# Another spacing of the expert-weight split over the attention slots, and earlier first loads

**Profile.** One profiled execution on the slowest core, in us unless ns is written; L12 is line 12 of the kernel. 1 busy time (PEld: TensorE's weight loads), 2 busy tenths in 40 slices (PEclk: granted clock), 3 DMA queues, 4 the chain that ended last, 5 costly groups with the idle time before them and its releaser, 6 DMA issues.

```text
span 764.0 us, 14065 instructions
## 1 busy us (share of the span) xinstructions
PE 635.7 (83%) x4313; PEld 299.5 (39%) x4314; DVE 411.0 (54%) x765; ACT 328.4 (43%) x395; POOL 230.2 (30%) x176
## 2 busy tenths in 40 slices
PE   8597698999989999899765230599999999999992
PEld 6331132323322232233112120466666666666661
DVE  5446468675775867758393746553333333333330
ACT  2167476775766858577752000022222222222220
POOL 3323024232142413322011022333344444444331
PEclk9799799998989999899986555599999999999997
DMA  6758787785786768868766557546777777755533
GB/s 198 236 192 294 221 250 236 207 292 164 265 259 195 280 163 293 282 199 290 228 217 231 165 178 256 191 115 190 193 192 194 195 207 210 190 107 92 82 42 43
DMA packets 64436, 153.44 MB, mean 201 GB/s; under 512 B 8261, under 2 KB 13894, under 8 KB 62854
## 3 DMA queue, kind: packets, MB, share of 16 engines
q1 hardware_dynamic: 44848, 98.58, 38.9%
q0 software_dynamic: 9632, 22.55, 15.7%
q10 hardware_dynamic: 9910, 31.75, 13.4%
HBM read 92.04 MB, written 58.46 MB: 197 GB/s over the span
## 4 chain that ended last, share of the span: by engine, by line
PE 45%; DMA 28%; DVE 10%; issue 7%; POOL 4%; SPq 4%; ACT 1%; ACTq 0%; POOLq 0%; DVEq 0%
PE S L1462 16%; DMA weight_parts<-wp 10%; PE O L1483 9%; DMA q_parts<-qs 7%; PE O L1317 4%; DMA out<-yo,slot_out 4%; PE MA L1357 3%; PE S L1278 3%; DMA residual<-x 3%; PE MA L1378 2%; PE S L1449 2%; PE MC L1357 2%; DMA zl<-osum 2%; SPq L477 2%; DVE wp L876 1%
## 5 line engine op out<-in xcount | busy, mean ns | idle before, releaser
L768 ACT ACTIVATE prob<-S 128x1024 f32<-128x1024 f32 x256 | 254.0, 1024 | 134.0 <-PE S L1278 112.1
L1462 PE MATMUL S<-W,xT 128*128 x1032 | 150.1, 303 | 1.2 <-DVE xT L1218 1.2
L1317 PE MATMUL O<-prob,V 128*32 128x512 f32 x1024 | 143.6, 634 | 0.0
L1278 PE MATMUL S<-Q,K 48*128 48x512 f16 x512 | 101.5, 409 | 30.9 <-ACT prob L768 25.0
L1462 PEld LDWEIGHTS S<-W,xT 128*128 128x128 f16 x1032 | 100.2, 99 | 39.0 <-issue 1.4
L687 POOL DMA_INDIRECT out<-yo,slot_out x43 | 68.9, 1602 | 121.6 <-ACT yo L818 71.3
L1278 PEld LDWEIGHTS S<-Q,K 48*128 48x128 f16 x512 | 24.1, 94 | 175.3 <-ACT prob L768 105.6
L1483 PE MATMUL O<-W,hT 128*128 (+1 forms) x344 | 90.3, 382 | 0.9 <-DVE hT L1238 0.9
L1226 DVE SCALAR_TENSOR_TENSOR hh<-S,act 128x320 f32<-128x320 f32 x43 | 21.1, 491 | 124.7 <-PE S L1462 124.7
L878 DVE SCALAR_TENSOR_TENSOR wp<-wf,wp 128x1024 f16<-128x1024 f32 x48 | 67.9, 1414 | 1.7
L663 POOL DMA_INDIRECT xg<-tokens_normed,slot_tok x43 | 42.4, 987 | 44.5 <-PE S L1449 32.2
(11 more groups left out here) (171 smaller groups left out, 679.2 us busy)
## 6 DMA issues: line engine op xcount, KB each, us to landing
wf<-wall ACTq DMA_DIRECT2D x48, 512.0 KB, 6.2
weight_parts<-wp SPq DMA_DIRECT2D x46, 512.0 KB, 7.3
W<-weight_parts SPq DMA_DIRECT2D x10, 2048.0 KB, 10.1
K<-k_parts SPq DMA_DIRECT2D x8, 1024.0 KB, 11.2
Q<-q_parts SPq DMA_DIRECT2D x8, 1024.0 KB, 7.5
k_parts<-ks SPq DMA_DIRECT2D x24, 256.0 KB
q_parts<-qs SPq DMA_DIRECT2D x24, 256.0 KB
ctx<-ctx_in SPq DMA_DIRECT2D x8, 512.0 KB, 9.3
```

Source lines behind the costliest of these rows:

```text
L768: act.activation(prob[:, u % RING, :], S[u % 2][:, :], ACT.Exp, scale=SCALE).then_inc(g.exp, 1)
L1278: last = pe.matmul(S[u % 2][:, s * T:(s + 1) * T], K[par][r0:r0 + rows_, 2 * g4 + n, st * P:(st + 1) * P], Q[par][r0:r0 + rows_, 2 * g4 + ...
L1317: last = pe.matmul(O[g4 % 2][2 * DK * j:2 * DK * (j + 1), :], V[par][:, st, head(g4, j), :], prob[:, u % RING, (j % 2) * T:(j % 2 + 1) * T ...
L1462: last = pe.matmul(ps, xT[par][:, xp * TT + k, :], W[:, bass.ds(off + (w * WCOL + (2 * k + n) * F), F)], start=(k == 0 and (xp, w) == (0, 0)),
```

**Old kernel.**

- median of 3 runs: 766.06 us (765.71 to 769.58)
- profiled execution, its own time: 765.71 us
- its span in the profile: 764.0 us
- TensorE busy: 635.7 us (83%)
- VectorE busy: 411.0 us (54%), of it 108.2 in the split (L876 40.3, L878 67.9)
- ScalarE busy: 328.4 us (43%), of it 254.0 in the exponentials
- VectorE idle ahead of L876, waiting for stores of weight_parts: 28.4 us, 7 times
- DMA engines busy, 0 to 34 us: 71%, 217 GB/s
- DMA engines busy, 34 to 95 us: 71%, 235 GB/s
- DMA engines busy, 395 to 445 us: 60%, 193 GB/s
- start of the first and of the last of the eight ks casts (L968): 15.9 and 327.5 us

**Computes.**

```python
x = x + tanh(g_xattn[0]) * attention(layernorm(x), ctx_2048, Wq, bq, Wk, bk, Wv, bv, Wo, bo)
# attention, for each batch and head:
#   scores = einsum('bhkt,bhks->bhts', q, k) * 16 ** -0.5
#   out = Wo @ einsum('bhts,bhks->bhkt', softmax(scores), v) + bo
t = layernorm(x).reshape(2048, 512)
top_w, top_i = top_k(softmax(t @ gate_w.T), 2)          # 12 experts, two for each row
cw = scatter(top_w / sum(top_w), top_i)
out = sum over e of (silu(t @ w1[e].T) * (t @ w3[e].T)) @ w2[e].T * cw[:, e]
x = x + tanh(g_ffn[0]) * out.reshape(x.shape)
```

**Patch.** The table STEPS goes. Slot 1 now splits eight quarters, at steps 1, 3, 5, 7, 9, 11, 13 and 14, in place of seven at 4, 6, 8, 10, 12, 13 and 14. Slots 2 to 7 split four each, at 2, 7, 12 and 14; slots 6 and 7 had a fifth at step 9. Slot 8 splits ten in place of nine, with one more at step 11. Slot 9 keeps its four, and the sum stays 46. ScalarE issues the first two loads ahead of its first bias addition in slot 0, and the third and fourth at the start of its slot 1. The wait for the reads of K and Q ahead of the four loads goes.

```diff
-        STEPS = {0: (), 1: (4, 6, 8, 10, 12, 13, 14), 2: (2, 7, 12, 14),
-                 3: (2, 7, 12, 14), 4: (2, 7, 12, 14), 5: (2, 7, 12, 14),
-                 6: (2, 7, 9, 12, 14), 7: (2, 7, 9, 12, 14), 8: (0, 2, 4, 6, 7, 9, 10, 12, 13),
-                 9: (2, 2, 10, 10)}
-
         def quarters(t):
 
-            if t.i is None and t.add not in (2, 3, 4, 5):
-                steps = STEPS[t.add]
-                first = At(None, 0, sum(len(STEPS[n]) for n in range(t.add)))
+            if t.i is None and t.add == 0:
+                return []
+            first = At(t.i, 4 * t.mul, 4 * t.add)
+            if t.i is None and t.add == 1:
+                steps, first = (1, 3, 5, 7, 9, 11, 13, 14), At(None, 0, 0)
+            elif t.i is None and t.add == B:
+                steps = (0, 2, 4, 6, 7, 9, 10, 11, 12, 13)
+            elif t.i is None and t.add == B + 1:
+                steps, first = (2, 2, 10, 10), At(None, 0, QUARTERS - 6)
             else:
-                steps = STEPS[t.add]
-                first = At(t.i, len(steps) * t.mul, sum(len(STEPS[n]) for n in range(t.add)))
+                steps = (2, 7, 12, 14)
             return [(v, first.before(-n)) for n, v in enumerate(steps)]
...
                     if not b_:
                         if a:
                             if not guard:
+                                for n in range(2):
+                                    load_quarter(At(None, 0, n))
                                 act.wait_ge(s_wq, 16 * 3)
...
                     if not guard and t.i is None and t.add == 1:
-                        act.wait_ge(g.qk, KQ_READS)
-                        for n in range(WFS):
+                        for n in range(2, WFS):
                             load_quarter(At(None, 0, n))
```

**Effect.** New time over old: 1.0116, so slower.

The kernel after takes 775.88 us (775.4 to 781.46, 5 runs), the kernel before, beside it, 768.4 us (765.71 to 770.2, 5 runs). The ratio is 1.0116, 95% interval 1.0073 to 1.0161: slower by 1.2%. The prediction had 767.6 us and a range of 761 to 773. Of the 17 runs of the kernel before that stand beside the last three experiments, three in a slower state are left out of every median, ratio and range.

The account below looks back on a forecast made before the run. TensorE and ScalarE set attention slots, or VectorE's wait for a free wp buffer where quarters crowd. 766.1 - 1.9 + 2.0 - 2.0 - 0.5 + 4.0 = 767.6 us, range 761 to 773.

Parts of the forecast that it names:

- five small terms: Load issues off the path -1.9, their bytes +2.0, slot 1 -2.0, slots 6 and 7 -0.5, slot 8 +4.0 us.
- Slot 1 would lose half of its excess of 4.4 us (-2.0): Slot 1: first split moving from v=4 to v=1 unblocks early ones, despite an eighth quarter; -2.0 us.
- Four load issues leave the path (-1.9), their bytes cost about 2.0: Start: issues between Q's landing and the first exponential go, -1.9 us; their 2 MB move among earlier transfers, +2.0.
- Slots 6 and 7 give back 0.5: Slots 6 and 7: each loses a quarter, mostly idle VectorE time; -0.5 us.
- Slot 8 grows by 3 to 5 (+4.0): Slot 8: a tenth quarter at v=11 waits for the v=9 quarter's store, moving the slot's end later; +4.0 us.
- The strongest slow case: Loads delay the first Q by 4 us, slot 1 stays as long, slot 8 grows by 5; 773 us.

Follow-up runs that it names:

- the last three experiments: The changed kernel with eight late quarters in slot 1 (ratio 1.0118), with slot 1 as before (1.0098), and unaltered again (1.0122), each against the kernel before.

**Why the prediction was wrong.**

The forecast was no change, 767.6 us, as the sum of five small terms (they add up to 767.7); the kernel took 775.88 us against 768.4. The sum started from 766.1, the median of the kernel before over three runs, which is 768.4 over five, so 2.3 us of the miss lie there; the rest is in the terms: +1.5 us was forecast and +7.5 measured by the medians.

**Main cause.** The largest single part of the loss is the eighth quarter in slot 1: in the profiles the slot grew from 50.9 to 56.7 us. Slot 1's eight quarters put alone into the kernel before cost 0.69% (0.46 to 0.91), 771.52 against 766.78 us; the early loads alone cost 0.49% (0.23 to 0.75), the tenth quarter of slot 8 alone 0.31% (0.05 to 0.57). They add up to 1.49% where 1.16% (0.73 to 1.61) was measured for all. The loads and slot 8 together weigh as much or more: with slot 1 alone put back as it was, the changed kernel still took 0.98% (0.69 to 1.28) more than the kernel before.

1. *Slot 1 would lose half of its excess of 4.4 us (-2.0).* This step failed, and by the most: +5.8. The argument was that a first split at v=1 unblocks the early ones; that the slot gets one more quarter was noted and not priced. It also went by one wait for a store, 4.90 us, where slot 1 of the kernel before had three, 11.05 us together. Two wp buffers let two quarters be in flight. From the third quarter on a split needs the store of two quarters back, three of five waited for it before and five of six after, and ScalarE's exponentials and the osum copies stand behind it in order. The last split of the slot shows what a further quarter costs: it began 38.7 to 39.9 us after the slot's ks cast in the six profiles with seven quarters, at early or late steps, and 44.4 to 45.5 us after it in the five with eight. The slots themselves took 50.9, 50.6, 50.8, 51.4, 50.6 and, at the early steps, 49.4 us with seven, and 56.7, 55.8, 57.4, 56.8 and 55.4 us with eight. Early steps were thus worth 1 to 2 us in the profile and nothing in the times (ratio 0.9987, 0.9961 to 1.0012), and the eighth quarter about 6. A slower TensorE clock isn't the reason: with eight quarters at late steps TensorE was busy for 40.1 and 40.3 us of the slot, and for 40.1 to 40.3 in four of the profiles with seven. The price could have been had from VectorE's timeline of the kernel before: the last two quarters of slot 1 came 2.1 us apart, so an eighth would first need the store of the quarter split at 81.75 to land, and the chain's last store wait there was 7.14 us.

```profile
81.75 0.69 DVE L876 TENSOR_SCALAR wp<-wf 128x1024 f16<-128x1024 f32 x1 [5.16 <-DMA weight_parts<-wp]
...
83.85 0.69 DVE L876 TENSOR_SCALAR wp<-wf 128x1024 f16<-128x1024 f32 x1
```

2. *Four load issues leave the path (-1.9), their bytes cost about 2.0.* Both terms were mis-sized. No load issue stands between the landing of Q and the exponential any more, but the score matmuls that had run beside the issues do: 0.70 us are left of 1.87, a gain of 1.2. Q landed at 38.07 us in place of 33.91, so the bytes cost 4.2 us, and the first exponential came 3.0 us later, 38.77 against 35.78. Between 16 and 30 us ScalarE's queue took 32.6% of the transfer engines, and SyncE's fell from 66.9 to 35.8%, 2.91 to 1.63 MB. K could be read only at 28.58 us in place of 23.92. The Trainium skill has it in "DMA: Bandwidth & Descriptors", section "Issuing engines are not separate DMA queues": transfers started by different engines run on the same 16 DMA engines and interleave. The trace agrees, by the two shares above. With only the first pair of loads moved ahead, the K and Q reads went out at 24.75 and 28.89 us and the kernel took 765.93 us against 768.59 (ratio 0.9987, 0.995 to 1.0024). It is the second pair, issued at 17.84 us beside the writes of k_parts (16.5) and q_parts (19.5), that costs: in the five profiles with both pairs moved ahead the Q read went out at 31.8 to 33.4 us, in the six others at 28.1 to 29.1.

3. *Slots 6 and 7 give back 0.5.* More was given back, 4.6 us between the ks casts of slots 2 and 7 in the two profiles. But that stretch varied from 227.4 to 233.0 us among the executions profiled, and the profile of before, 232.6, was near the long end, so how much of it belongs to the change is open. Slot 7 itself, to its last osum copy, was 0.1 us shorter.

4. *Slot 8 grows by 3 to 5 (+4.0).* The mechanism held: the split at v=11 takes the wait for the store that stands behind the normalised tokens, and the copy of t1 came at 417.4 in place of 410.9, which is 2.2 us more than the 4.3 by which the slot began late. The slot grew by these 2.2 us in the profile of the changed kernel. In the profiles with nine quarters the slot took 52.7 to 54.6 us, in the five with ten it took 56.1 to 57.5. What the step missed is that the last stores reach into slot 9, whose first act is a read of the sums behind them in SyncE's order: it took 4.49 to 4.59 us in the profiles with ten and 2.45 to 2.48 in those with nine, and from the end of slot 8 to the end of the wait for W pass 49.0 to 49.5 us in all five profiles with ten, 45.8 to 47.5 in those with nine. Together that is 5.5 us in the changed kernel, in the trace, so the forecast 4.0 was near it in part by luck: slot 8 grew by less, and slot 9 was not in it.

The strongest slow case that was named, 773 us, had the loads at 4 us, slot 8 at 5 and slot 1 unchanged. Its first two terms were close to the traces; it lacked slot 1's growth.

**What stays open.** Eight quarters at late steps, put alone into the kernel before, took 768.81 us against 768.59 (ratio 0.9999, 0.9977 to 1.002), though their profile has slot 1 at 57.4 us. Inside the changed kernel early and late steps took the same, 776.99 and 776.32 us, and slot 1 as before took 772.54. In the profiled executions later slots take back little of the growth: from the ks cast of slot 1 to that of slot 7 pass 278.8 to 283.6 us in the six profiles with seven quarters in slot 1, and 284.7 to 288.6 in the five with eight, 4.6 us more in the mean. Why the unprofiled times of the one kernel don't show it isn't known; its profiled execution was the longest of its ten. Times spread widely in the kernel before (763.15 to 771.61 on one chip, 759.69 to 769.07 on another). Slot 1's share of the time thus came out between nothing and some 5 us, less certain than its length.

**What to carry to other kernels.**

Work that goes through n buffers with a store behind each has a rate, n quarters for each turn of split, issue and landing. A slot in which that work already waits has no room: ask when its last piece can begin before and after, and price an added piece at the wait for the store that it needs, however early the first piece is started (here the last split began some 5.6 us later, with early steps and late ones). An instruction that leaves the path gives back only what nothing else was hidden behind (here 1.2 of 1.9 us). A transfer that is moved out of the way of an instruction is moved into the way of other transfers, so look at what the other queue carries at the new moment. A piece added near the end of a stage is paid there and again where the next stage's first transfer queues behind its store.

**What was not expected of the hardware.**

Two pairs of 512 KB loads did not cost alike. The first, issued at 10.4 us, put off the K and Q reads by less than 1 us (24.75 and 28.89 against 23.92 and 28.29), and the second, issued at 17.8 us, by more than 3 us further (28.58 and 32.44). The DMA engines were 62% busy from 16 to 28 us before and 71% after, far from full, and still the writes of q_parts took 10.66 us in place of 6.88 on the chain. In this stretch a mean share of 71% did not mean that room was left for a transfer that the chain waited for.
